# Mamba scan: gate's tanh in the slot of its projection, block work of VectorE respread, decay rows loaded partly within the scan

**Profiler page.** The page is one execution under the profiler, slowest core; times in us unless marked ns, Lnnn a source line. Parts: engine busy times, 40 slices in busy tenths (PEclk is TensorE's granted clock), DMA queues, the critical chain, the costliest instruction groups (busy, mean ns, idle before and its releaser), DMA issues. The chain is left out here.

```text
span 2415.1 us, 64780 instructions; the slowest of 8 cores (2389.8 to 2415.1 us)
## 1 busy us (share of the span) xinstructions
PE 2131.6 (88%) x27857; PEld 1888.6 (78%) x27857; DVE 2100.4 (87%) x3021; ACT 1862.2 (77%) x2492; POOL 222.4 (9%) x280
## 2 busy tenths in 40 slices
PE   4099999999999999999999999947688888869999
PEld 4099999999999999999999999947355565544455
DVE  6899999999999999999999999968677777766266
ACT  4499999999999999999999999835566666543122
POOL 0000000100100010010001001003233333210000
PEclk8599999999999999999999999975788887789999
DMA  8565656665665666665666664031322222239500
GB/s 264 159 196 188 211 182 192 207 195 187 213 199 187 210 193 197 202 200 192 210 194 201 204 193 140 2 107 52 86 72 64 66 73 62 66 116 322 198 1 9
DMA packets 156634, 375.04 MB, mean 155 GB/s; under 512 B 16741, under 2 KB 60517, under 8 KB 155066
## 3 DMA queue, kind: packets, MB, share of 16 engines
q1 hardware_dynamic: 152922, 369.10, 48.9%
q10 hardware_dynamic: 3424, 1.79, 0.3%
HBM read 361.52 MB, written 5.11 MB: 152 GB/s over the span
## 5 line engine op out<-in xcount | busy, mean ns | idle before, releaser
L697 ACT ACTIVATE att_side<-gat_left,gat_right 128x1024 fp8e4<-128x1024 f32 x1320 | 1385.8, 1136 | 35.3 <-DVE att_sel L791 34.2
L811 PE MATMUL att_ps_v<-gat_vals,att_sel 128*128 128x132 f16 x16384 | 1137.6, 221 | 101.5 <-DVE att_sel L791 89.7
L811 PEld LDWEIGHTS att_ps_v<-gat_vals,att_sel 128*128 128x128 fp8e4 x16384 | 1002.7, 97 | 113.1 <-DVE att_sel L791 104.0
L819 PE MATMUL att_ps_v<-gat_vals,gat_mask 128*128 128x132 f16 x8192 | 699.7, 220 | 0.0
L791 DVE TENSOR_TENSOR att_sel<-att_side,gat_mask 128x1024 uint32<-128x1024 uint32 x512 | 629.2, 1232 | 13.5 <-issue 3.3
L819 PEld LDWEIGHTS att_ps_v<-gat_vals,gat_mask 128*128 128x128 fp8e4 x8192 | 537.3, 96 | 0.0
L775 DVE TENSOR_SCALAR att_side<-gat_left,att_neg_right 128x1024 uint8<-128x1024 f32 x728 | 523.5, 753 | 0.0
L150 DVE TENSOR_SCALAR gat_mask<-gat_adjr 128x2048 uint8<-128x2048 f32 (+1 forms) x273 | 317.0, 1162 | 19.6 <-DMA gat_adjr<-in_adj_w_dram 13.9
L141 POOL TENSOR_TENSOR gat_adjr<-gat_adjr,gat_ident 128x128 f32<-128x128 f32 x64 | 57.3, 897 | 1432.9 <-DMA gat_adjr<-in_adj_w_dram 1432.6
L997 DVE SCALAR_TENSOR_TENSOR ssm_cv<-ssm_raw,ssm_cw,ssm_cv 128x512 f32<-128x512 f32 x144 | 118.6, 825 | 14.1 <-ACT ssm_raw L984 11.5
L1017 PE MATMUL ssm_ps_r<-ssm_ut,ssm_wx 128*128 128x512 f32 x96 | 70.2, 824 | 60.6 <-DVE scan_zs L1556 60.5
(11 more groups left out here) (296 smaller groups left out, 2148.6 us busy)
## 6 DMA issues: line engine op xcount, KB each, us to landing
gat_adjr<-in_adj_w_dram SPq DMA_DIRECT2D x512, 512.0 KB, 4.9
gnn_adjr<-in_adj_own_dram SPq DMA_DIRECT2D x16, 2048.0 KB, 13.7
ssm_crow<-cum_d SPq DMA_DIRECT2D x64, 256.0 KB, 3.1
gat_left<-left_t SPq DMA_DIRECT2D x120, 128.0 KB, 6.1
ssm_erow<-cum_d SPq DMA_DIRECT2D x128, 64.0 KB, 3.2
gat_mask<-in_x_dram SPq DMA_DIRECT2D x4, 1024.0 KB, 12.3
att_d<-att_att SPq DMA_DIRECT2D x8, 512.0 KB, 5.5
rows_xr<-in_x_dram SPq DMA_DIRECT2D x4, 1024.0 KB, 11.3
```

The lines of the kernel that those rows point to most:

```text
L697: op = nc.scalar.activation(side[:, step % SIDE_RING, hh, j % ST, :], left[:, run % 2, hh, :], ACT.Sigmoid, bias=right[:, t, h:h + 1], sca ...
L811: nc.tensor.matmul(ps[:, b, hh * HC:(hh + 1) * HC], sel[:, step % SEL_RING, hh, i, b * P:(b + 1) * P].bitcast(F8), vals[:, k * ST + i, pai ...
L819: return nc.tensor.matmul(ps[:, b, 0:COLS].rearrange("p (h x) -> p h x", h=HP)[:, :, HC // 2:HC], masks.place(mask, w * NT + t).squeeze(1) ...
```

**Starting point.**

- median time of 3 runs: 2412.99 us
- profiled execution, its own time: 2416.86 us
- its span (slowest core, core 4): 2415.1 us
- spans of the 8 cores: 2389.8 to 2415.1 us
- busy PE / DVE / ACT / POOL: 2131.6 / 2100.4 / 1862.2 / 222.4 us
- first and last state add of the scan start at: 1721.1 and 2140.0 us
- window 1765 to 1978 us, within the scan: PE 177.61, DVE 167.74, ACT 138.59, POOL 72.90 us busy, PE clock 0.87 of full

**Reference program.**

```python
zxbcdt = x @ W_in
z, xBC, dt = jnp.split(zxbcdt, [D_INNER, D_INNER + CONV_DIM], axis=-1)
xBC = jax.nn.silu(conv_b + sum(xp[:, k:k + L, :] * conv_w[:, k] for k in range(4)))
xh, Bmat, Cmat = jnp.split(xBC, [D_INNER, D_INNER + D_STATE], axis=-1)
dt = jax.nn.softplus(dt + dt_bias)
A_cum = jnp.cumsum(einsum('bclh,h->bhcl', dtc, A), axis=-1)      # per chunk
Lmat = jnp.exp(segsum(dA))
Y_diag = jnp.einsum('bcln,bcsn,bhcls,bcshp->bclhp', Cc, Bc, Lmat, xdt)
states = jnp.einsum('bcln,bhcl,bclhp->bchpn', Bc, decay_states, xdt)
# scan over the chunks: h <- h * chunk_decay + states
Y_off = jnp.einsum('bcln,bchpn,bhcl->bclhp', Cc, prevs, jnp.exp(A_cum))
Y = (Y_diag + Y_off + xh * D[:, None]).reshape(Bsz, L, D_INNER) * jax.nn.silu(z)
Y = Y * jax.lax.rsqrt(jnp.mean(Y * Y, axis=-1, keepdims=True) + EPS) * norm_w
out = Y @ W_out @ W_lin + b_lin
```

**Patch.**

- The tanh of a z group is taken by ACT at the end of the slot of its projection, not in the next slot between the gaps and the exponents. VectorE's gate product stays in the next slot, but ahead of the mixing.
- Sums of squares: two columns in slot r = 1 and two in r = 3, where all four were in r = 1.
- VectorE: `apply_gate` moves up right behind the state add, `add_skip` behind the mixing and the decay product, and the silu of groups 0 and 1 one slot later.
- The ring of four for `crow` and `erow` together becomes a ring of three for `crow` and one of two for `erow`, each with its own semaphores. Ahead of the scan only two `crow` and one `erow` are loaded, behind the first `cc` load, which was last; the others are loaded within the scan. `load_decays(i)` waits for the decay product of i - 2 where it waited for that of i - 4.

```diff
-SEG_RING = 4
+CROW_RING, EROW_RING = 3, 2
+        def load_gaps(sp, i):
+            if i >= CROW_RING:
+                sp.wait_ge(sem["exp_done"], i - CROW_RING + 1)
...
+        def load_decays(sp, i):
+            if i >= EROW_RING:
+                sp.wait_ge(sem["cd_ready"], i - EROW_RING + 1)
...
-                    sp.wait_ge(cum_out, 32)
-                    for i in range(SEG_RING):
-                        load_segment(sp, i)
                     double_columns(sp, 0)
+                    sp.wait_ge(cum_out, 16)
+                    for i in range(2):
+                        load_gaps(sp, i)
+                    sp.wait_ge(exp_out, 16)
+                    load_decays(sp, 0)
...
+            SUMS_AT = (1, 3)
+            SILU_LAG = (0, 3), (1, 3), (2, 2)
...
                 @block.sync
                 def _(sp):
-                    for i in range(SEG_RING, NT):
-                        load_segment(sp, i)
+                    load_decays(sp, 1)
+                    for i in range(2, NT):
+                        load_gaps(sp, i)
+                        load_decays(sp, i)
                         if i % TB == 1 and i > TB:
                             double_columns(sp, i // TB)
...
@@ ScalarE, slot q
                         if q + 2 < NT:
                             take_gaps(q + 2)
-                        for m, g in z_due(q - 1):
-                            take_gate(m, g)
                         if q + 2 < NT:
                             take_exponents(q + 2)
                         if r == 3 and n >= 1:
                             take_squares(n - 1, 0)
                         if r == 0 and n >= 2:
                             take_squares(n - 2, 1)
+                        for m, g in z_due(q):
+                            take_gate(m, g)
                         for m, g in due(q, 0):
                             take_group(act, m, g)
...
@@ VectorE, slot q
                         if q > 0:
                             add_state(q - 1)
+                        if n >= 1 and r >= 2:
+                            apply_gate(n - 1, r - 2)
                         tap()
                         if q + 1 < NT:
                             mask_products(q + 1)
-                        if n >= 1 and r < 2:
-                            add_skip(n - 1, r)
+                        for m, g in z_due(q - 1):
+                            make_gate(m, g)
                         if q + 1 < NT:
                             make_mixing(q + 1)
                             decay_columns(q + 1)
-                        tap()
-                        if n >= 1 and r >= 2:
-                            apply_gate(n - 1, r - 2)
-                        for m, g in z_due(q - 1):
-                            make_gate(m, g)
-                        tap()
+                        if n >= 1 and r < 2:
+                            add_skip(n - 1, r)
                         while taps:
                             tap()
-                        for m, g in due(q, 2):
-                            silu(dve, m, g)
+                        for g, lag in SILU_LAG:
+                            for m, f in due(q, lag):
+                                if f == g:
+                                    silu(dve, m, g)
...
@@ TensorE, slot q
                             project_out(n - 2, r, ps_a[:, OUT_AT:OUT_AT + C])
-                            if r == 1:
-                                sum_squares(n - 2)
+                            if r in SUMS_AT:
+                                sum_squares(n - 2, SUMS_AT.index(r))
```

More of the change, by code:

```diff
@@ L882, in mamba_layer @@
         decay = k.sb("decay", [P, 2, NT, HM])
-        crow = k.sb("crow", [P, SEG_RING, HM * P])
-        erow = k.sb("erow", [P, SEG_RING, 2, P])
+        crow = k.sb("crow", [P, CROW_RING, HM * P])
+        erow = k.sb("erow", [P, EROW_RING, 2, P])
         HALO = TAPS - 1
@@ L899, in mamba_layer, with gaps_landed, decays_landed @@
         sem = {n: k.sem(n) for n in names}
-        segment_in = [k.sem(f"segment_in{u}") for u in range(SEG_RING)]
+        crow_in = [k.sem(f"crow_in{u}") for u in range(CROW_RING)]
+        erow_in = [k.sem(f"erow_in{u}") for u in range(EROW_RING)]
         cc_in = k.sem("cc_in")
[L903 to L911, removed]
-            rows = slice(i * HM, (i + 1) * HM)
-            sp.dma_start(crow[:, u, :], cum_d[0, rows, :].rearrange("h l -> (h l)").partition_broadcast(P)
-                         ).then_inc(segment_in[u], 16)
+        def gaps_landed(engine, i):
+            engine.wait_ge(crow_in[i % CROW_RING], 16 * (i // CROW_RING + 1))
+        def decays_landed(engine, i):
+            engine.wait_ge(erow_in[i % EROW_RING], 32 * (i // EROW_RING + 1))
+        def load_gaps(sp, i):
+            if i >= CROW_RING:
+                sp.wait_ge(sem["exp_done"], i - CROW_RING + 1)
+            rows = slice(i * HM, (i + 1) * HM)
+            sp.dma_start(crow[:, i % CROW_RING, :], cum_d[0, rows, :].rearrange("h l -> (h l)").partition_broadcast(P)
+                         ).then_inc(crow_in[i % CROW_RING], 16)
+        def load_decays(sp, i):
+            if i >= EROW_RING:
+                sp.wait_ge(sem["cd_ready"], i - EROW_RING + 1)
+            u = i % EROW_RING
+            by_half = cum_d[1, i * HM:(i + 1) * HM, :].rearrange("(j k) l -> k j l", k=2)
             for half in range(2):
-                sp.dma_start(erow[half * S:(half + 1) * S, u, :, :],
-                             cum_d[1, rows, :].rearrange("(j k) l -> k j l", k=2)[half].partition_broadcast(S)
-                             ).then_inc(segment_in[u], 16)
+                sp.dma_start(erow[half * S:(half + 1) * S, u, :, :], by_half[half].partition_broadcast(S)
+                             ).then_inc(erow_in[u], 16)
         def double_columns(sp, n):
@@ L1075, in mamba_layer @@
             exps = s.sem("exps")
-            da_ready = s.sem("da_ready")
             sums_ps = s.sem("sums_ps")
-            cum_ready = s.sem("cum_ready")
             cum_out = s.sem("cum_out")
+            exp_out = s.sem("exp_out")
             late_in = s.sem("late_in")
@@ L1175, in _ @@
                     act.wait_ge(sums_ps, 1)
-                    nc.scalar.activation(cum[:, :], sums_at(0), ACT.Copy).then_inc(cum_ready, 1)
+                    nc.scalar.activation(cum[:, :], sums_at(0), ACT.Copy).then_inc(exps, 1)
                     act.wait_ge(sums_ps, 2)
                     turned = ps_t[:, 0, 0:2 * P].rearrange("p (s l) -> p s l", s=2)
[L1179 to L1182, removed]
+                    for v, what in enumerate((ACT.Copy, ACT.Exp)):
+                        nc.scalar.activation(cumt[:, v, :, :], turned, what).then_inc(exps, 1)
+                        act.wait_ge(exps, v + 5)
                         act.dma_start(cum_d[v, :, :].rearrange("(s r) l -> r s l", s=2), cumt[:, v, :, :]
-                                      ).then_inc(cum_out, 16)
+                                      ).then_inc((cum_out, exp_out)[v], 16)
                     act.wait_ge(sums_ps, 3)
@@ L1265, in _ @@
                     nc.vector.tensor_tensor(da[:, :, :], dt[:, :, :], al[:, :].unsqueeze(1).to_broadcast([P, NT, HM]),
-                                            ALU.mult).then_inc(da_ready, 1)
+                                            ALU.mult).then_inc(arg_ready, 1)
                     silu(dve, 0, 0)
@@ L1309, in _ @@
                                          start=True, stop=True).then_inc(wc_ps, 1)
-                    pe.wait_ge(da_ready, 1)
+                    pe.wait_ge(arg_ready, 3)
                     flat = da[:, :, :].rearrange("p t h -> p (t h)")
                     nc.tensor.matmul(sums_at(0), upto[:, :], flat, start=True, stop=True).then_inc(sums_ps, 1)
-                    pe.wait_ge(cum_ready, 1)
+                    pe.wait_ge(exps, 4)
                     for half in range(2):
@@ L1357, in out_landed @@
                     engine.wait_ge(sem["out_ps"], q - 2 * TB + 1)
-                    if q % TB == 1:
-                        engine.wait_ge(sem["ss_ps"], q // TB - 1)
+                    if q % TB in SUMS_AT:
+                        engine.wait_ge(sem["ss_ps"], 2 * (q // TB - 2) + SUMS_AT.index(q % TB) + 1)
             def out_read(engine, q):
@@ L1363, in out_read @@
                     engine.wait_ge(sem["yo_ready"], q - 2 * TB + 1)
-                    if q % TB == 1:
-                        engine.wait_ge(sem["ss_ready"], q // TB - 1)
+                    if q % TB in SUMS_AT:
+                        engine.wait_ge(sem["ss_ready"], 2 * (q // TB - 2) + SUMS_AT.index(q % TB) + 1)
             with nc.Block() as block:
@@ L1405, in take_gaps @@
                     def take_gaps(i):
-                        segment_landed(act, i)
+                        gaps_landed(act, i)
                         if i >= 2:
@@ L1411, in take_gaps @@
                         for h in range(HM):
```

(42 more changed lines are left out.)

**Outcome.** The edit saved 2.9% of the run time.

The changed kernel takes 2342.14 us (median of 4 runs, 2336.72 to 2377.37), where the kernel before took 2411.07 us (median of 4 runs beside it). The ratio is 0.9714, with a 95% interval of 0.969 to 0.9739: about 69 us less. The forecast was 2371 us in a range of 2347 to 2391, so the direction was right and the gain was forecast too small. A ratio leaves out the runs in which one half of the chip's cores ran at a lower clock, so it can differ from the quotient of the medians given beside it.

The account below looks back on a forecast made before the run. It took TensorE's wait for the gate's PSUM bank to lengthen slots 2 and 3; 36 us over 14 blocks, less 2, plus about 8 at the start made 42 us, so 2371 us, range 2347 to 2391.

Parts of the forecast that it names:

- The wait and where it sat: Slots 2 and 3: conv projection waits for the gate's PSUM bank, 60.6 us idle; without it about 5.1 and 5.8 us.
- Slots 0 and 1: Scan block: silu moved out of slot 0 gives 0.5 us, VectorE being full there; no gain named for slot 1.
- a falling clock: TensorE's clock drops after each column-load wait: blocks take 28 us, time 2425 us; slower by over 2% had chance 0.03.
- The new wait: C's column load behind decay rows on SyncE: lands at 8.5 us, 5.5 would do; TensorE waits 3 us, VectorE about 2.
- its terms 3.8, 1.25, 1.2 and 2.5: Slot 2, us: decay product ends 3.8 in, issuing decay rows 1.25, issuing both column loads 1.2, landing 2.5.
- hidden behind the state add: Scan: the halved sums of squares hide behind the state add; no time was given for them.
- its gains of 3.7 and 0.5 less the net 2.6: Per block: slots 2 and 3 some 3.7 us less, silu 0.5, new wait takes part back, net 2.6 us.
- The sum: Whole kernel: 36 us over 14 blocks, less 2 for the fifteenth, start about 8 us sooner; 42 us in all.
- 2 off for the one behind them: Fifteenth block, which has only the new wait: loses 2 us.
- the net gain of a block: Each of the 14 blocks that project: net 2.6 us less, 36 us in all.
- The start: Scan's start: column load moves ahead of twelve others, so the first groups start about 8 us sooner.

**Why the prediction was right in direction and too small in size.**

**Main cause.** The time fell from 2411.07 to 2342.14 us because TensorE no longer waits for the gate to leave its PSUM bank. That wait fell from 60.6 to 0.6 us in the profiled core. Moving only the gate in the kernel before (ScalarE's tanh a slot earlier, VectorE's gate product ahead of the mixing, the product of y by the gate ahead of that) shortened the scan, the time from the first to the last state add as the mean of the 8 cores, from 416.8 to 327.9 us; the whole change brought it to 354.0. The ratios of the whole times were 0.9669 (interval 0.9598 to 0.974) and 0.9714 (0.969 to 0.9739), which these intervals do not tell apart.

**The wait and where it sat: right.** The forecast said that in slots 2 and 3 the conv projection, and with it the state's product, waits for the gate, and that slot 2 would then take about 5.1 us and slot 3 about 5.8. With the gate moved alone they took 5.16 and 5.45 us (6.60 and 8.37 before).

**Slots 0 and 1: the term that was too small.** The forecast took VectorE to be full in slot 0 and gave that slot a gain of 0.5 us, for a silu (VectorE's last step on a conv group) moved out of it, and slot 1 none. With the gate moved alone and every silu in its old slot, slot 0 fell from 6.40 to 5.39 and slot 1 from 6.23 to 5.60: 1.64 us a block. The whole change brought them to 5.43 and 5.47, so the moved silus and the rest added 0.1 us. It was TensorE that was full in slot 0, not VectorE. Means over the 8 cores and blocks 2 to 13:

| | slot 0: length, TensorE busy, VectorE busy, clock | slot 1: the same |
|---|---|---|
| before | 6.40, 6.40, 5.75, 0.82 | 6.23, 6.06, 5.37, 0.77 |
| gate alone moved | 5.39, 4.99, 5.35, 1.00 | 5.60, 5.34, 5.33, 0.80 |
| after | 5.43, 5.22, 5.22, 0.98 | 5.47, 4.65, 5.40, 0.89 |

One reason is TensorE's clock, which had fallen behind the wait of slot 3. Busy times on core 4 of the kernel before (PE, PEld, DVE, ACT, POOL, then the clock as a share of full); the first stretch starts 1.5 us ahead of a slot 0 and ends with it, the second is the slot 1 behind it:

```profile
1844.40:1852.60 8.20, 8.20 (x36) 5.74 (x34) 5.67 (x10) 5.47 (x14) 1.84 (x3) 0.58 0.14 33
1852.60:1859.90 7.30, 6.56 (x49) 5.28 (x48) 5.53 (x11) 4.33 (x14) 2.21 (x3) 1.00 0.35 96
```

TensorE was busy in all 8.20 us of the first at 0.58 of its clock, so mostly at 1.2 GHz in place of 2.4. This is one of the slow cases: 3 of the 12 slots 0 of this core had such a clock, the others 0.84 to 0.97. Over blocks 2 to 13, on core 0, before, after, and with the gate moved alone:

```profile
1761.20:2091.10 329.90, 270.71 (x1513) 191.14 (x1512) 254.97 (x408) 208.94 (x589) 107.60 (x144) 0.86 0.23 68
```

```profile
1747.00:2023.60 276.60, 248.56 (x1508) 177.83 (x1507) 246.45 (x409) 211.16 (x599) 120.59 (x144) 0.91 0.30 81
```

```profile
1744.30:2003.40 259.10, 245.51 (x1513) 176.15 (x1512) 240.06 (x410) 211.69 (x588) 121.93 (x144) 0.93 0.31 86
```

The same products kept TensorE busy for 270.71, 248.56 and 245.51 us, as the granted clock rose from 0.86 to 0.91 and 0.93: the mean over the cores was 0.849 before and 0.915 after. The Trainium skill (TensorE: Matmul & The Clock Gate, Part 1) says that the clock is passed at half rate by default and that activity releases it. The rows agree: the kernel with the shorter idle times had the higher clock. The forecast named a falling clock only as a way to a slower kernel; it worked the other way.

What the clock is worth can be estimated from the kernel before by itself. Its slots 0 and 1 together took about 11.7 us in the blocks in which the lower level held for 3.5 us of them, about 14.2 us where it held for 6, and 12.63 us in the mean of 96 pairs. So an estimated 0.9 of the 1.64 us (12.63 less 11.7) go with the clock. The other 0.7 us were not taken apart. Two things that the rows show may have a share: the wait pushed TensorE's work out of slot 3 into this pair (75.6 of its instructions on average fell into it before, 70.1 with the gate moved alone), and VectorE's tap behind the state add was slowed by GpSimd, as the last section describes.

**The new wait: right in kind, too large in size.** The forecast saw that the load of C's columns now stands on SyncE behind decay rows that wait for the decay product of slot 2, and put the columns at 8.5 us into slot 2 (its terms 3.8, 1.25, 1.2 and 2.5 add up to 8.75). In a block of the profiled core the product that needs them started at 8.4. The forecast then took TensorE to need them at 5.5 and wait 3 us a block. TensorE waited 13.6 us in all, in 11 blocks. Ahead of that product stand the transposes, the output product (0.71 us in that block) and now half of the sums of squares (0.95 us), which the forecast had put down as hidden behind the state add without letting them fill this wait as well; there TensorE was idle for 1.74 us. With the column load issued one step earlier the wait disappeared and the scan took 336.0 in place of 354.0 us: 0.8 us a block in blocks 2 to 13 (22.25 in place of 23.05), where the forecast took off 1.6 (its gains of 3.7 and 0.5 less the net 2.6), and 8.4 us in the first two and last two blocks.

**The sum.** The forecast had 36 us for 14 blocks at 2.6, 2 off for the one behind them, and 8 at the start: 42. Measured were 4.55 us a block (27.60 to 23.05) in blocks 2 to 13, 23.4 us more than forecast for these twelve. Blocks 0 and 1 together gained 2.2 us where 5.2 were forecast. The last two gained 5.9 where 2 were to be lost. So the scan gained about 28 us more than forecast, which makes up the distance from 42 to the measured 69. The step that failed is the net gain of a block: slots 0 and 1 gave 1.7 us and not 0.5, since TensorE and not VectorE held slot 0, and the pair of slots 2 and 3 gave 2.8 and not 2.1.

**The start: right.** The forecast was about 8 us. From TensorE's product for the cumulative sums to the scan's first product it took 17.76 us before, 10.33 after, and 10.30 with only the loads changed, as means over the cores: 7.4 us less (8.3 on the slowest core).

**What the rest of the change is worth.** With the gate moved alone the scan took 327.9 us, with the whole change 354.0. Of these 26.1 us the column load's place in SyncE's order accounts for 18.0. The other 8.1 lie in the silus, skips and halved sums of squares, and were not taken apart; slot 3, where half of the sums went, takes 6.08 us with the column load one step earlier against 5.45 with the gate moved alone. So the part of the change that was meant to even out VectorE's work gained nothing by itself that these runs show.

**Neither half of the gate's move suffices.** In the changed kernel, with VectorE's product alone put back the scan took 385.4 us, with ScalarE's tanh alone put back 380.1, with both 384.8, against 354.0. Each of the four is one profiled execution.

**What to carry to other kernels.**

When an engine waits for a buffer at a point that stands ahead of a recurrence, count the slots behind the wait too: here, with the gate moved alone, the slots that did not wait gave 1.6 of the 6.0 us a block, at least in part through TensorE's clock. Bring a hand-over forward on every engine of its chain at once, since an engine that takes its work in order and meets an input too late only moves the wait: with only one half moved the scan took 380 to 385 us in place of 354.0. When a ring is made shorter, look at what stands behind its loads in the issuing engine's order; a load whose own waits are over takes on the wait of the one ahead of it, here for 18.0 us of the scan.

**What the runs showed of the hardware that was not expected.**

VectorE and GpSimd slow each other, and which one pays depends on their order. A tap is one of VectorE's multiply-and-add steps of the convolution. Timeline rows on core 4, both in a slot 0, of the kernel before and of the kernel after:

```profile
1766.25 0.61 POOL L1399 TENSOR_TENSOR scan_hd<-ssm_hs,ssm_decay 128x256 f32<-128x256 f32 x1 [5.86 <-DVE ssm_hs L1533]
1766.26 1.15 DVE L997 SCALAR_TENSOR_TENSOR ssm_cv<-ssm_raw,ssm_cw,ssm_cv 128x512 f32<-128x512 f32 x1
```

```profile
1775.88 0.75 DVE L1007 SCALAR_TENSOR_TENSOR ssm_cv<-ssm_raw,ssm_cw,ssm_cv 128x512 f32<-128x512 f32 x1
...
1776.01 1.09 POOL L1414 TENSOR_TENSOR scan_hd<-ssm_hs,ssm_decay 128x256 f32<-128x256 f32 x1 [2.14 <-DVE ssm_hs L1554]
```

Before, the state add of this slot had waited 2.36 us for TensorE, GpSimd's product started 0.01 us ahead of VectorE's tap, and the tap took 1.15 us. After, the state add waited for nothing, the tap was first and took 0.75 us, and GpSimd took 1.09. Over all 63 GpSimd products of this kind the mean rose to 928 ns, from 684 before; no state add waited for GpSimd on any core of either profiled execution. The Trainium skill (SBUF — State Buffer, Who interferes with whom) says that a VectorE instruction with two SBUF inputs and a GpSimd one that reads SBUF contend for a shared pair of ports, and that the order of issue decides who blocks; these rows agree.

TensorE's clock can also fall with no wait in front of it. On core 0 of the kernel before TensorE was busy without a pause from 1758.2 to 1773.1, and still the clock was at its lower level in the last 3.2 us of this:

```profile
1766.86 1.84 PE L1692 MATMUL scan_ps_a<-ssm_one,scan_sq 128*128 128x1 f32 x16
```

```profile
1763.00:1769.80 6.80, 6.80 (x54) 5.49 (x55) 5.95 (x11) 5.69 (x18) 3.05 (x4) 1.00 0.31 80
1769.90:1773.10 3.20, 3.20 (x11) 2.17 (x11) 3.17 (x6) 1.70 (x6) 1.20 (x2) 0.50 0.22 63
```

Shortly before, from 1766.86, TensorE had done slot 1's sixteen one-column products for the sums of squares. With the gate moved alone they stand in slot 1 too, and slot 1 had a mean clock of 0.80 although slot 0 had 1.00; with half of them moved to slot 3 it had 0.89. Whether these products bring the clock down was not tested.
